# Attention block with V products over two key tiles at a time, a third probability tile and a single split output tile

### What does this kernel compute?

```python
residual = x
h = _ada_norm(x, cond, ln1_g, ln1_b, ada1_w, ada1_b)
q = _split_heads(h @ wq + bq)
k = _split_heads(h @ wk + bk)
v = _split_heads(h @ wv + bv)
sin, cos = _rotary_sin_cos(x.shape[1])
q = _apply_rotary(q, sin, cos)
k = _apply_rotary(k, sin, cos)
scores = jnp.einsum('bhqd,bhkd->bhqk', q, k) / np.sqrt(HD).astype(np.float32)
scores = jnp.where(attn_mask[:, None, None, :], scores, -jnp.inf)
attn = jax.nn.softmax(scores, axis=-1)
out = jnp.einsum('bhqk,bhkd->bhqd', attn, v)
out = out.transpose(0, 2, 1, 3).reshape(x.shape[0], x.shape[1], H)
x = residual + out @ wo + bo
residual = x
h = _ada_norm(x, cond, ln2_g, ln2_b, ada2_w, ada2_b)
ff = jax.nn.gelu(h @ ff_w1 + ff_b1, approximate=False) @ ff_w2 + ff_b2
return residual + ff
```

### What does the change do?

`probs_v` takes a pair of key tiles and issues their matmuls back to back. For this a third probability tile, `probs2`, is placed at 198 KiB, where the second unit's `o_t` pair was; the exponentials rotate over three tiles, and the tile of `s` is free once the products of `s - 3` are done. `o_t` is now one pair, so that splitting the output of a unit waits for all four output projections of the unit before. The written orders of every engine and of the DMA queue are new, and with them the choice of PSUM banks. Of the orders, the diff below keeps the opening of TensorE's, two stretches of it further on, and the opening of SyncE's; the rest of TensorE's, VectorE's, ScalarE's and GpSimd's are rearranged in the same way.

```diff
--- before.py
+++ after.py
@@ -66,7 +66,7 @@
     "probs": 162, "ada0": 162,                          "act_t": 162,
     "v0": 178, "v1": 182, "h32_start": 178,             "h32_b0": 178, "act32": 178,
     "o32": 186, "ada_out": 186, "cond": 187, "mask": 187.5, "mask8": 189.5,
-    "o_t": 190, "ada1": 190,                            "h2_t1": 190,
+    "o_t": 190, "ada1": 190, "probs2": 198,                          "h2_t1": 190,
     "x_ln": 206,
     "x_res0": 210,
     "row_bias": 218, "ones": 218,
@@ -118,8 +118,8 @@
...
-        probs = at("probs", [P, 2, GRP, S])
-        o_t = [pair(f"o_t{i}", [P, 2, S], "o_t", 8 * i, 4) for i in range(2)]
+        probs_tiles = at("probs", [P, 2, GRP, S]), at("probs2", [P, GRP, S])
+        o_t = pair("o_t", [P, 2, S], kib=4)
...
-        QK_BANK = ((0, 1, 0, 1), (1, 0, 0, 1), (1, 0, 0, 1), (1, 0, 0, 0))
-        V_BANK = ((0, 0, 0, 0), (0, 0, 0, 1), (1, 0, 1, 0), (1, 1, 0, 1))
-        WO_BANK = ((1, 1, 0, 1), (0, 1, 1, 1), (0, 1, 0, 1), (0, 1, 0, 0))
-        NORM_BANK = (0, 0, 1, 1)
-        MAX_BANK = ((1, 1), (0, 0), (0, 1), (0, 0))
+        QK_BANK = ((0, 1, 0, 1), (0, 1, 0, 0), (0, 0, 1, 0), (1, 1, 0, 1))
+        V_BANK = ((0, 0, 0, 0), (1, 0, 1, 1), (1, 0, 1, 0), (1, 0, 1, 0))
+        WO_BANK = ((0, 1, 0, 1), (1, 0, 1, 0), (0, 1, 1, 1), (0, 1, 0, 0))
+        NORM_BANK = (1, 0, 0, 1)
+        MAX_BANK = ((0, 0), (1, 0), (0, 0), (1, 0))
         ADA_BANK = (0, 1)
-        SUM_BANK = ((1, 0), (1, 1), (0, 0), (0, 1))
+        SUM_BANK = ((1, 1), (1, 0), (1, 0), (1, 0))
...
+        def probs(u, s):
+
+            turn = (2 * TT * u + s) % 3
+            return probs_tiles[0][:, turn, :, :] if turn < 2 else probs_tiles[1]
...
-            def probs_v(u, half, s):
-
-                g, c = s // TT, s % TT
-                if s == 0:
+            def probs_v(u, half, k):
+
+                g = 2 * k // TT
+                if k == 0:
                     pe.wait_ge(v_ready, TT * (u + 1))
-                if c == 0 and due(2 * u + g):
+                if 2 * k % TT == 0 and due(2 * u + g):
                     pe.wait_ge(o_done, 2 * u + g)
-                for hh in range(GRP):
-                    pe.wait_ge(exp_done, TILES * u + GRP * s + hh + 1)
-                    col = (GRP * g + hh) * HD
-                    last = nc.tensor.matmul(ps_o[hh * HD:(hh + 1) * HD, :], v[half][:, c, col:col + HD], probs[:, s % 2, hh, :],
-                                            start=(c == 0), stop=(c == TT - 1))
-                last.then_inc(pv_done, 1)
+                for s in (2 * k, 2 * k + 1):
+                    c = s % TT
+                    for hh in range(GRP):
+                        pe.wait_ge(exp_done, TILES * u + GRP * s + hh + 1)
+                        col = (GRP * g + hh) * HD
+                        last = nc.tensor.matmul(ps_o[hh * HD:(hh + 1) * HD, :], v[half][:, c, col:col + HD], probs(u, s)[:, hh, :],
+                                                start=(c == 0), stop=(c == TT - 1))
+                    last.then_inc(pv_done, 1)
...
                 transpose_start(0)
+                transpose_start(1)
                 conditioned(0, 0)
-                transpose_start(1)
+                warm(1)
                 transpose_conditioned(0, 0)
+                transpose_start(2)
                 warm(1)
-                transpose_start(2)
                 transpose_start(3)
-                warm(1)
                 warm(1)
                 warm(1)
                 conditioned(0, 1)
@@ -535,422 +542,410 @@
                 project(0, 0, 0, 0, range(2, 4))
                 project(0, 0, 1, 0, range(2, 4))
...
+                transpose_max(2, 0, 0)
+                probs_v(1, 1, 2)
+                first_scores(2, 0, 19, 20)
+                second_scores(1, 1, 7, (2,))
+                first_scores(2, 0, 21)
+                second_scores(1, 1, 7, (3,))
                 pe.wait_ge(raw_done, 14)
-                transpose_max(2, 0, 0)
-                second_scores(1, 1, 7, (0,))
-                first_scores(2, 0, 18)
-                second_scores(1, 1, 7, (1,))
-                pe.wait_ge(recip_t_done, 4)
+                values(3, 1, 0, 1, range(0, 1))
+                probs_v(1, 1, 3)
+
...
+                second_scores(3, 1, 7, (0, 1))
+                transpose_norm2(0, 3)
+                second_scores(3, 1, 7, (2, 3))
                 probs_v(3, 1, 3)
-                pe.wait_ge(res_added, 8)
-                transpose_sum(3, 1, 1)
-                second_scores(3, 1, 4, (1, 2, 3))
-                pe.wait_ge(max_lo_done, 8)
-                project_out(2, 0, 0)
...
                     i = GRP * s + hh
                     act.wait_ge(second_done, TILES * u + i + 1)
-                    if hh == 0 and due(2 * TT * u + s - 1):
-                        act.wait_ge(pv_done, 2 * TT * u + s - 1)
-                    nc.scalar.activation(probs[:, s % 2, hh, :], second_bank(u, i)[0][:], ACT.Exp).then_inc(exp_done, 1)
+                    if hh == 0 and due(2 * TT * u + s - 2):
+                        act.wait_ge(pv_done, 2 * TT * u + s - 2)
+                    elif u == hh == 0 and s == 2:
+                        act.wait_ge(ada_done, ADA_HALVES + 1)
+                    nc.scalar.activation(probs(u, s)[:, hh, :], second_bank(u, i)[0][:], ACT.Exp).then_inc(exp_done, 1)
...
             def o_hi(u, half, g):
                 act.wait_ge(o_done, 2 * u + g + 1)
-                if due(4 * (u - 1)):
-                    act.wait_ge(wo_done, 4 * (u - 1))
-                elif u == 0:
+                if u > 0:
+                    act.wait_ge(wo_done, 4 * u)
+                else:
...
             def split_o(u, half, g):
 
                 pool.wait_ge(o_done, 2 * u + g + 1)
-                if due(4 * (u - 1)):
-                    pool.wait_ge(wo_done, 4 * (u - 1))
+                pool.wait_ge(wo_done, 4 * u)
                 if u == 1:
                     pool.wait_ge(ada_done, ADA_HALVES + 1)
-                nc.gpsimd.tensor_copy(o_t[half][0][:, g, :], o32[:, g, :]).then_inc(o_hi_done[u], 1)
+                nc.gpsimd.tensor_copy(o_t[0][:, g, :], o32[:, g, :]).then_inc(o_hi_done[u], 1)
                 pool.wait_ge(o_hi_done[u], g + 1)
-                nc.gpsimd.tensor_tensor(o_t[half][1][:, g, :], o32[:, g, :], f32(o_t[half][0][:, g, :]),
+                nc.gpsimd.tensor_tensor(o_t[1][:, g, :], o32[:, g, :], f32(o_t[0][:, g, :]),
                                         ALU.subtract).then_inc(o_lo_done[u], 1)
...
             def start():
                 load(vecs, 'vecs', vecs_in)
+                load(ident, 'ident', ident_in)
+                load(mask8, 'mask', mask_in)
                 load_first(0)
-                load(mask8, 'mask', mask_in)
-                load(ident, 'ident', ident_in)
                 load_ada(0, 0)
                 load_first(2)
+                load_half('wq', 0)
                 load_ada(0, 1)
-                load_half('wq', 0)
+                put_mask()
                 load_half('wk', 0)
-                put_mask()
                 load(sin, 'sin', consts_in)
+                load_ln(1, 0)
+                load_half('wv', 0)
                 ones_rows(1)
+                load_ln(1, 1)
+                first_mask_row()
                 load(cos, 'cos', consts_in)
-                load_half('wv', 0)
+                load_half('wq', 1)
                 ones_rows(0)
-                load_half('wq', 1)
+                load_half('wk', 1)
+                load_ada(1, 1)
                 load_ada(1, 0)
-                first_mask_row()
-                load_ln(1, 0)
-                load_half('wk', 1)
-                load_ln(1, 1)
-                load_half('wv', 1)
-                load_bias()
-                load_ada(1, 1)
+                mask_row(1, 1, 0)
+                load_weight('wo', slice(0, 512), w_in['wo', 0])
                 stack_start(0, 2)
-                mask_row(1, 1, 0)
                 stack_start(1, 2)
                 stack_start(0, 3)
                 stack_start(1, 3)
-                load_v_bias()
                 stack_hi(0, 0, 2)
+                load_half('wv', 1)
                 stack_lo(0, 0, 2)
                 stack_hi(0, 0, 3)
                 stack_second_hi(0, 0, 2)
                 stack_lo(0, 0, 3)
                 stack_second_hi(0, 0, 3)
                 max_rows(0, 0, 0)
...
```

More of the change, by code:

```diff
@@ L397, in project_out @@
                 for g in range(2):
-                    for p, (o, w) in enumerate(three_products(o_t[half], W["wo"])):
+                    for p, (o, w) in enumerate(three_products(o_t, W["wo"])):
                         last = nc.tensor.matmul(out[:], o[:, g, t * P:(t + 1) * P], w[:, 2 * half + g, :], start=(g == p == 0),
@@ L548, in start @@
+                values(0, 0, 0, 0, range(0, 1))
+                project(0, 0, 2, 0, range(1, 4))
+                values(0, 0, 0, 0, range(1, 2))
+                gather(0, 0)
+                pe.wait_ge(raw_done, 2)
```

(294 more changed lines are left out.)

879 lines of the change are left out of this document (311 added, 568 removed).

### What does the profiler show before the change?

The page is one execution under the profiler, slowest core; times in us unless marked ns, Lnnn a source line. Parts: engine busy times, 40 slices in busy tenths (PEclk is TensorE's granted clock), DMA queues, the critical chain, the costliest instruction groups (busy, mean ns, idle before and its releaser), DMA issues.

```text
span 413.4 us, 5835 instructions; the slowest of 8 cores (410.7 to 413.4 us)
## 1 busy us (share of the span) xinstructions
PE 392.3 (95%) x1960; PEld 287.9 (70%) x1960; DVE 242.4 (59%) x461; ACT 242.2 (59%) x527; POOL 141.2 (34%) x144
## 2 busy tenths in 40 slices
PE   0999989989999999999999999999999999999996
PEld 0577657745675758666546788888888888888885
DVE  1769989998878788867789584572311311111013
ACT  1245869798987998899976285574432222222220
POOL 3224884752786682940473300040405000000000
PEclk9999999998999999999999999999999999999999
DMA  7889658262151515250618861000000020000002
GB/s 199 250 226 302 154 131 189 81 147 61 34 123 53 128 54 124 70 120 28 205 28 239 268 213 46 0 0 2 1 2 0 18 85 0 0 2 0 0 2 102
DMA packets 21290, 38.08 MB, mean 92 GB/s; under 512 B 3960, under 2 KB 7546, under 8 KB 20428
## 3 DMA queue, kind: packets, MB, share of 16 engines
q1 hardware_dynamic: 18060, 31.41, 28.4%
q10 hardware_dynamic: 3200, 6.29, 4.9%
HBM read 23.50 MB, written 2.17 MB: 62 GB/s over the span
## 4 chain that ended last, share of the span: by engine, by line
PE 77%; DVE 9%; DMA 5%; SPq 4%; POOL 3%; issue 2%; ACT 1%; DVEq 0%; POOLq 0%
PE banks L975 21%; PE banks L982 21%; PE banks L375 7%; PE banks L467 6%; PE banks L480 6%; PE banks L451 5%; PE banks L399 5%; PE banks L387 3%; DVE neg_max L1472 3%; DMA x_res<-in_x 2%; DMA wv<-in_wv 2%; SPq L2089 1%; POOL x_res L1906 1%; SPq L2098 1%; DVE h_norm L1516 1%
## 5 line engine op out<-in xcount | busy, mean ns | idle before, releaser
L1472 DVE TENSOR_REDUCE neg_max<-banks 128x1 f32<-128x512 f32 x128 | 83.2, 682 | 17.8 <-PE banks L451 17.1
L1068 ACT ACTIVATE banks<-banks,neg_max 128x512 f32<-128x512 f32 x128 | 85.2, 668 | 14.0 <-DVE neg_max L1472 13.2
L1826 DVE TENSOR_TENSOR act_t_lo<-act,act_t_hi 128x512 fp32r<-128x512 f32 x32 | 22.6, 705 | 113.7 <-ACT act_t_hi L1317 113.7
L1309 ACT ACTIVATE act<-banks,vecs 128x512 f32<-128x512 f32 x32 | 22.0, 689 | 97.6 <-PE banks L975 92.9
L1061 ACT ACTIVATE probs<-banks 128x512 f32<-128x512 f32 x128 | 71.8, 602 | 12.3 <-PE banks L467 10.0
L451 PE MATMUL banks<-k_stack,q_stack 97*128 97x512 f32 x128 | 49.8, 421 | 4.4 <-ACT banks L1068 2.3
L975 PE MATMUL banks<-h_t_hi,w_hi 128*128 128x512 f32 x128 | 50.3, 393 | 0.0
L467 PE MATMUL banks<-q_stack,k_stack 99*128 99x512 f32 x128 | 48.7, 421 | 1.4 <-ACT probs L1061 1.2
L975 PE MATMUL banks<-h_t_hi,w_lo 128*128 128x512 f32 x128 | 49.9, 389 | 0.0
L975 PE MATMUL banks<-h_t_lo,w_hi 128*128 128x512 f32 x128 | 49.8, 389 | 0.0
L982 PE MATMUL banks<-w_hi,act_t_lo 128*128 128x512 f32 x128 | 49.8, 389 | 0.0
(11 more groups left out here) (147 smaller groups left out, 703.0 us busy)
## 6 DMA issues: line engine op xcount, KB each, us to landing
ada<-in_ada_w SPq DMA_DIRECT2D x4, 1024.0 KB, 10.9
w<-in_ff_w ACTq DMA_DIRECT2D x4, 1024.0 KB, 8.2
o<-recip_scratch SPq DMA_DIRECT2D x32, 64.0 KB, 2.0
w<-in_ff_w SPq DMA_DIRECT2D x2, 1024.0 KB, 11.7
out<-x_res SPq DMA_DIRECT2D x8, 256.0 KB, 2.1
q_stack<-part_hi SPq DMA_DIRECT2D x28, 64.0 KB, 2.0
k_stack<-part_hi SPq DMA_DIRECT2D x28, 64.0 KB, 2.0
q_stack<-q_stack SPq DMA_DIRECT2D x7, 256.0 KB, 3.1
```

The costliest lines, as they stand in the source:

```text
L1068: nc.scalar.activation(first[i % 3][:], first[i % 3][:], ACT.Exp, bias=neg_max[:, half, i:i + 1], accum_out=sums[:, half, i:i + 1]).then_i ...
L1309: nc.scalar.activation(act32[:, j % 2, :], ps_z[j % 2][:], ACT.Gelu, bias=column("ff_b1", j)).then_inc(gelu_done, 1)
L1472: nc.vector.tensor_reduce(neg_max[:, half, i:i + 1], first[i % 3][:], AX_X, ALU.max, negate=True).then_inc(max_done, 1)
L1826: nc.vector.tensor_tensor(act_t[1][:, j % RING, :], act32[:, j % 2, :], f32(act_t[0][:, j % RING, :]), ALU.subtract).then_inc(act_lo_done, 1)
```

### How fast was the old version?

| what | value |
|---|---|
| measured, median of 3 | 415.98 us |
| profiled execution, own time | 415.21 us |
| its span on the slowest core | 413.4 us (cores 410.7 to 413.4) |
| PE busy | 392.3 us, 95% |
| DVE busy | 242.4 us, 59% |
| ACT busy | 242.2 us, 59% |
| POOL busy | 141.2 us, 34% |
| PE idle ahead of the first transposes (L408) | 11.0 us |
| PE idle ahead of the scores, L451 and L467 | 4.4 us and 1.4 us |
| PE in the chain that ended last | 77% |
| DMA, q1 | 31.41 MB, 28.4% of 16 engines |

### What was expected?

The prediction took TensorE to bound the kernel. From 415.98 us it subtracted 4.9 for the new joints and added 0.5 for new waits, giving 411.6 us, with a range of 407.0 to 416.2.

### Faster or slower?

The edit saved 0.99% of the run time.

The kernel after takes 411.95 us (median; 410.86 the lowest) against 415.98 us, a ratio of 0.9901 with a 95% interval of 0.9875 to 0.9928. The predicted step was 4.4 us; the measured ones are 4.0 and 3.0 us. One of the five executions of the first measurement took 459.03 us, with one die at a granted clock of 0.82, and is left out of the ratio.

The account below looks back on a forecast made before the run.

Parts of the forecast that it names:

- TensorE's stream as the bound: Whole kernel: TensorE is busy for 392.3 of the 413.4 us span, so its own stream's time counts.
- The joints as the source: Products with V on TensorE: about 14 new joints between adjacent key tiles save 4.9 us.
- The price of a joint: Products with V: two adjacent key tiles take 2.05 instead of 2.40 us, saving 0.35 us a pair.
- What is given back: New waits from pairs and the single output tile: mostly hidden by the new orders, losing perhaps 0.5 us.
- The way to a slower kernel: Score lines and start: pairs starve the scores, 7.4 us of new waits against 4.9 saved, 418.5 us; chance of slower 0.14.

### Why was the prediction right, and where it was not?

**TensorE's stream as the bound: right.** It was busy 392.3 of 413.4 us before and 390.2 of 410.2 us after. The step is found between the first dense projection and the MLP alone, 204.8 us before and 200.8 after (median of the cores), with the opening and the MLP unmoved.

**The joints as the source: right, and the main cause.** The prediction priced a joint between two key tiles at 0.35 us, from a lone key tile of 1.20 us and a touching pair of 2.05, and counted 14 new ones for 4.9 us. With every pair parted by one instruction and everything else of the change kept, the kernel took 418.83 us, 1.0008 of the kernel before on that chip, so the gain was gone; with half of the pairs parted it took 416.75 us, 0.9957; whole it measures 0.9901 and, measured again, 0.9928. So the joints carry the gain, and new orders, third tile and loads together give nothing that an interval of 0.9985 to 1.0031 can show, beyond making the joints possible. (The kernel before had two touching pairs and this one none, which is 0.7 us by the same price and inside that interval.) Two things in the fully parted kernel nearly cancel: its visible idle time was 1.1 us less than in the finished kernel, and its last block of V products waited some 0.6 us longer inside for its last exponential.

In each of these joints TensorE goes from matmuls with 128 columns of weights to matmuls with 32 and back. The step in is 0.33 us and the step out 0.34 where neighbours follow at 0.235, and two key tiles back to back take 1.85 us instead of twice 1.00. The Trainium skill, TensorEngine Tiling (Array Packing), Key Properties, says that changing the tiling mode, and not just the tile, drains TensorE. The trace agrees in kind: where nothing is waited for, the step is about 0.10 us longer on going into and out of such a block. A further 0.15 us is saved where two blocks touch, and no run here shows why.

**The price of a joint: mis-sized in part.** One price was used for all, 0.35 us. Where a score matmul stood between two tiles the parting cost 0.34 us; where a transpose of 16 columns stood there it cost 0.22 us. The timeline of the kernel after (core 2) shows what a transpose does right behind a block:

```profile
133.04 1.92 PE L487 MATMUL banks<-probs,v 128*32 128x512 f32 x16
134.89 0.28 PE L432 MATMUL banks<-ident,sums 128*16 128x128 f32 x1
134.93 0.48 PE L456 MATMUL banks<-k_stack,q_stack 97*128 97x512 f32 x1
135.24 0.63 PE L472 MATMUL banks<-q_stack,k_stack 99*128 99x512 f32 x2
```

Transpose and score matmul take 0.35 us here, hardly more than the score matmul alone right behind a block (0.34), while among full matmuls such a transpose adds about 0.11 (0.35 for the two instead of 0.235). So a transpose right behind a block hides the step out. Nine blocks of the kernel before had one there, and four of the kernel after. The sum is then 14 x 0.35 - 5 x 0.11 = 4.3 us, an estimate, not 4.9.

**What is given back: right in sum, and the slack was not free.** Half a microsecond was allowed for new waits. TensorE's idle time outside its first wait rose from 6.1 to 6.4 us, and the first projection started at 22.4 instead of 22.2 us. With the joints at 4.3 us that gives 3.8, against 4.0 measured first and 3.0 when measured again. But the prediction left it to the new orders to hide the new waits, and put no price on a kernel without them. With the old orders kept, three probability tiles and one output tile, and no pairing, the kernel took 435.26 us where the one before took 418.52, because the split of one unit then waited 32.9 us on GpSimd for the output projections of the unit before; pairing on top made it 439.48. Moving 14 of the finished kernel's 16 pairs one instruction group later cost 8.0 us. The rewritten orders earn no time themselves, but without them the same tiles and joints lose 17 to 21 us.

**The way to a slower kernel: did not happen.** If each pair had waited for exponentials, for "at least one pitch of 0.4 us", the time would have been 418.5 us by the prediction's sum. That 0.4 us is the duration of a score matmul; their pitch, from start to start, is 0.235 us, with which the same sum gives 16 x 0.235 + 1 = 4.8 us of waits, and no change. In the kernel after TensorE's second scores waited only 0.9 us for them. With the pairs moved later that wait was 3.4 us and the kernel took 420.94 us, so the danger was real and larger than the sum had it, and the placement avoided it.

### What carries over to other kernels?

Where small-column matmuls are mixed into a stream of full ones and TensorE is the bound, read the steps into and out of each small block from the timeline and price joining two blocks as the difference (here 0.34 us where a full matmul stood between, 0.22 us where a transpose did, about 4 us for 14 joints). Then look for what the joining needs, here a third buffer for the producer that was paid with the second output tile, and expect that those dependencies force the orders on all engines to be rewritten. When a block moves in a tight order, check the producer's wait for free buffers: one place later raised it from 1.2 to 5.3 us and cost twice what the joints had gained. And look inside the blocks too: a block that takes longer than its neighbours of the same shape hides a wait that no idle time counts.

### What did the runs show of the hardware that was not expected?

- The price of breaking a block of 32-column matmuls depends on what stands in between: 0.34 us for a full score matmul (97 or 99 rows by 128 columns), 0.22 us for a transpose of 16 columns. Right behind a block such a transpose adds 0.01 us, and among full matmuls 0.11. No run tried why.
- Stalls went with more lost time than their length. Two kernels on one chip, neither with the new joints: the one with old orders and new tiles was idle for 17.2 us outside its first wait, the one with new orders and all pairs parted for 5.3. The 11.9 us more went with 16.4 us more time (435.26 against 418.83). The granted clock was 0.83 and 0.89 of full speed in the two stretches with the stalls (180 to 210 and 210 to 240 us), and 1.00 and at least 0.97 there in the other kernel. In the kernel before, a stretch at the lower level, 1.2 GHz, has its dense matmuls 0.42 to 0.43 us apart instead of 0.23:

```profile
99.54 0.63 PE L375 MATMUL banks<-h_t_lo,wq_hi 128*128 128x512 f32 x1
99.97 0.63 PE L375 MATMUL banks<-h_t_hi,wq_lo 128*128 128x512 f32 x1
100.39 0.63 PE L375 MATMUL banks<-h_t_hi,wq_hi 128*128 128x512 f32 x1
```

- Chips differ by more than half of this gain: the kernel before took 415.92 us on one and 418.52 us on another, whose mean granted clock was 0.983 against 0.997. In the traces most of it lies in the dense tail: from the first matmul of the MLP to the end the two kernels with parted pairs took 187.1 us on the slower chip, and the kernels before and after 185.0 in their traces, with a granted clock of 0.97 against 1.00 between 232 and 320 us. Only ratios to the same kernel on the same chip could show a step of 1%.
